# An audio tower on eight cores: the four-bit weights loaded in one transfer per unit instead of four

**Profiler page.** How to read it: one execution, slowest core, us unless ns; L and a number is a source line. 1 busy time by engine, 2 the same in 40 slices (tenths; PEclk the granted TensorE clock), 3 DMA queues, 4 the chain that set the end, 5 groups by cost and what they waited for, 6 DMA issues and landing times.

```text
span 118.6 us, 1670 instructions; the slowest of 8 cores (112.4 to 118.6 us)
## 1 busy us (share of the span) xinstructions
PE 91.1 (77%) x564; PEld 63.6 (54%) x564; DVE 70.3 (59%) x151; ACT 52.8 (45%) x81; POOL 38.4 (32%) x52
## 2 busy tenths in 40 slices
PE   6945997882999976324999990799644999959991
PEld 3332774652726423103597970796535586837890
DVE  0045832956708489507948999873699525574431
ACT  4138135026080065848395649416949603244200
POOL 8704006231002033374007145062546504017700
PEclk9995599998555897555599998559997699999999
DMA  2986999999999999999399999950000000000222
GB/s 72 191 201 200 250 265 295 299 184 246 222 204 230 218 242 288 173 225 209 95 210 196 277 213 224 219 107 0 0 0 0 0 6 0 0 3 0 77 89 88
DMA packets 14730, 17.84 MB, mean 150 GB/s; under 512 B 1441, under 2 KB 12449, under 8 KB 14722
## 3 DMA queue, kind: packets, MB, share of 16 engines
q1 hardware_dynamic: 14722, 17.74, 66.6%
HBM read 16.98 MB, written 0.75 MB: 150 GB/s over the span
## 4 chain that ended last, share of the span: by engine, by line
PE 34%; DMA 26%; SPq 15%; DVE 9%; ACT 6%; issue 6%; POOL 1%; DVEq 0%; ACTq 0%; POOLq 0%
DMA x_stage<-in_x_turned 13%; DMA w_stage<-in_Wqkv 13%; SPq L249 6%; PE acc L321 6%; PE acc L322 5%; PE acc L323 5%; PE unit_bank L477 4%; PE o_bank L424 3%; PE s_bank L412 3%; SPq L233 3%; SPq L228 2%; ACT v_diag L624 2%; SPq L229 2%; DVE k_diag L983 2%; DVE swapped L968 2%
## 5 line engine op out<-in xcount | busy, mean ns | idle before, releaser
L321 PE MATMUL acc<-weights,acts 128*128 128x512 f32 (+3 forms) x40 | 18.4, 460 | 6.2 <-DVE weights L918 1.9
L322 PE MATMUL acc<-weights,acts 128*128 128x512 f32 (+3 forms) x40 | 17.4, 436 | 0.0
L323 PE MATMUL acc<-weights,acts 128*128 128x512 f32 (+3 forms) x40 | 17.4, 434 | 0.0
L321 PEld LDWEIGHTS acc<-weights,acts 128*128 128x128 f32 (+2 forms) x40 | 8.5, 212 | 13.9 <-issue 6.5
L925 DVE SCALAR_TENSOR_TENSOR acts<-x_stage,columns,acts 128x368 fp32r<-128x368 f32 x8 | 5.2, 674 | 12.0 <-ACT acts L568 12.0
L323 PEld LDWEIGHTS acc<-weights,acts 128*128 128x128 f32 (+2 forms) x40 | 8.6, 216 | 2.2
L322 PEld LDWEIGHTS acc<-weights,acts 128*128 128x128 f32 (+2 forms) x40 | 8.6, 216 | 1.6
L766 POOL TENSOR_TENSOR qkv<-qkv,tables 128x368 f32<-128x368 f32 x5 | 5.4, 1085 | 12.1 <-DVE swapped L968 12.1
L321 PE MATMUL acc<-hT_hi,wqkv_hi 128*128 128x368 f32 x24 | 9.2, 384 | 0.1
L591 ACT ACTIVATE x_stage<-x_stage 128x1024 f32<-128x1024 f32 x6 | 6.0, 1044 | 6.5 <-DMA x_stage<-in_ffn_units 6.5
L568 ACT ACTIVATE acts<-x_stage,columns 128x368 fp32r<-128x368 f32 x8 | 4.6, 593 | 9.7 <-DMA x_stage<-in_x_turned 9.5
(11 more groups left out here) (132 smaller groups left out, 204.9 us busy)
## 6 DMA issues: line engine op xcount, KB each, us to landing
unit_stage<-in_ffn_units SPq DMA_DIRECT2D x12, 256.0 KB, 9.0
x_stage<-in_ffn_units SPq DMA_DIRECT2D x12, 256.0 KB, 6.9
row_stage<-in_ffn_units SPq DMA_DIRECT2D x8, 256.0 KB, 8.1
w_stage<-in_W SPq DMA_DIRECT2D x3, 512.0 KB, 12.9
w_stage<-in_Wqkv SPq DMA_DIRECT2D x3, 512.0 KB, 14.9
x_stage<-in_x_turned SPq DMA_DIRECT2D x3, 368.0 KB, 11.9
row_stage<-in_x_rows SPq DMA_DIRECT2D x2, 512.0 KB, 14.0
w_stage<-in_Wo SPq DMA_DIRECT2D x1, 1024.0 KB, 9.6
```

The source lines that it names most:

```text
L321: nc.tensor.matmul(bank, lh, rh, start=first, stop=False)
L322: nc.tensor.matmul(bank, lh, rl, start=False, stop=False)
L323: return nc.tensor.matmul(bank, ll, rh, start=False, stop=last)
```

**Timings so far.**

| what | value |
|---|---|
| time, median of 2 runs | 121.06 us (120.19 to 121.93) |
| the profiled execution | 120.4 us, span of its slowest core 118.6 us |
| spans of the eight cores | 112.4 to 118.6 us |
| busy: PE, DVE, ACT, POOL | 77%, 59%, 45%, 32% of the span |
| DMA | 17.84 MB, 14730 packets, of which 12449 from 512 B to 2 KB |
| the chain that ended last | PE 34%, DMA 26%, SyncE's queue 15%, DVE 9%, ACT 6% |
| issues of unit transfers (L249) | 32 of 256 KB each, 4.5 to 13.2 us to landing |

**Computes.**

```python
h = tok(x, W, b, g1, b1, g2, b2)       # norm of 1024, times W[1024, 512], norm of 512
h = h + attn(norm(h), Wq, bq, Wk, bk, Wv, bv, Wo, bo)
h = h + ffn(norm(h), ...)

def ffn(input, pweight, nweight, exps, mask_weight, scale, ...):    # pweight, nweight: [512 out, 512 in, 4 bits]
    mask = sigmoid(mask_weight)
    soft = sigmoid(pweight) - sigmoid(nweight)
    weight = einsum('oin,n->oi', soft, exps * mask) * scale[0]      # [512 out, 512 in]
    return einsum('bsi,oi->bso', input, weight) + bias
```

**Patch.** Before, a unit came in four transfers, one per bit, each into 32 partitions: partition 32n+i held bit n of the features i, i+32, i+64, i+96, positive and negative. After, a unit is one transfer of 1024 rows of 1 KB into all 128 partitions: partition 8f+c holds feature f of a group of 16, c being one of the eight pairs of sign and bit, and the eight groups stand side by side in the partition. The gate matrices follow that layout: the identity is multiplied by the gates of the eight pairs and summed over them, once for each of the two halves of a quadrant, into a matrix that GpSimd clears first. Tanh works on four pieces of 256 elements in each partition instead of on 1024 in a row. The bytes, the row length of 1 KB in HBM, the number of tanh instructions and of matmuls and their shapes, and the order of transfers stay.

```diff
-UNIT_LOADS = BITS
+COLS = 2 * BITS
+FEATS = P // COLS
+PAIR = Q // FEATS
...
-        unit_signs = [s[:, 0:2 * UNIT].rearrange("p (a b o) -> p a b o", a=2, o=UNIT_OUT) for s in slots]
+        unit_halves = [s[:, 0:2 * UNIT].rearrange("p (g i o) -> p i g o", i=PAIR, o=UNIT_OUT) for s in slots]
...
-        gate_sums = sb("gate_sums", [P, 2, Q])
+        gate_sums = sb("gate_sums", [P, PAIR, Q])
+        signed_gates, gate_terms = sb("signed_gates", [P, COLS]), sb("gate_terms", [P, FEATS, COLS])
...
-                bits = ffn_units[u].rearrange("(b i) (a n o) -> n i a b o", i=Q, a=2, n=BITS)
-                for n in range(BITS):
-                    sp.dma_start(unit_signs[u % UNIT_SLOTS][quadrant(n)], bits[n]).then_inc(unit_here[u], 16)
+                bits = ffn_units[u].rearrange("f (c o) -> (f c) o", o=UNIT_OUT).rearrange("(g p) o -> p g o", p=P)
+                slot = slots[u % UNIT_SLOTS][:, 0:2 * UNIT].rearrange("p (g o) -> p g o", o=UNIT_OUT)
+                sp.dma_start(slot, bits).then_inc(unit_here[u], 16)
...
-                pe.wait_ge(gate_sums_s, BITS + 1)
+                pe.wait_ge(gate_sums_s, PAIR)
...
-                for a in range(2):
-                    pe.wait_ge(unit_tanh, 2 * u + a + 1)
+                for i in range(PAIR):
+                    pe.wait_ge(unit_tanh, PAIR * u + i + 1)
                     for b in range(P // Q):
-                        mm = nc.tensor.matmul(unit_total[u % 2][quadrant(b), :], gate_sums[:, a, :],
-                                              unit_signs[u % UNIT_SLOTS][:, a, b, :], start=(a == 0), stop=(a == 1))
+                        mm = nc.tensor.matmul(unit_total[u % 2][quadrant(b), :], gate_sums[:, i, :],
+                                              unit_halves[u % UNIT_SLOTS][:, i, b, :], start=(i == 0), stop=(i == PAIR - 1))
...
-                act.wait_ge(unit_here[u], 16 * UNIT_LOADS)
-                t = unit_signs[u % UNIT_SLOTS][:, sign]
+                act.wait_ge(unit_here[u], 16)
+                t = unit_halves[u % UNIT_SLOTS][:, i]
                 nc.scalar.activation(t, t, ACT.Tanh, scale=0.5).then_inc(unit_tanh, 1)
...
+                nc.gpsimd.memset(gate_sums[:], 0.0).then_inc(zeroed, 1)
...
                 dve.wait_ge(gate_step, 3)
+                nc.vector.tensor_scalar(signed_gates[:, 0:BITS], gate, 1.0, None, ALU.mult).then_inc(gate_step, 1)
+                nc.vector.tensor_scalar(signed_gates[:, BITS:], gate, -1.0, None, ALU.mult).then_inc(gate_step, 1)
+                dve.wait_ge(gate_step, 5)
                 dve.wait_ge(ident_set, 1)
-                for n in range(BITS):
-                    rows = quadrant(n)
-                    nc.vector.tensor_scalar(gate_sums[rows, 0, :], ident[rows, rows], gate[rows, n:n + 1], None, ALU.mult).then_inc(gate_sums_s, 1)
-                dve.wait_ge(gate_sums_s, BITS)
-                nc.vector.tensor_scalar(gate_sums[:, 1, :], gate_sums[:, 0, :], -1.0, None, ALU.mult).then_inc(gate_sums_s, 1)
+                nc.vector.tensor_tensor(gate_terms[:], ident[:].rearrange("p (f c) -> p f c", c=COLS),
+                                        signed_gates[:].unsqueeze(1).broadcast_to([P, FEATS, COLS]), ALU.mult).then_inc(gate_step, 1)
+                dve.wait_ge(gate_step, 6)
+                dve.wait_ge(zeroed, ZEROED_GATES)
+                for i in range(PAIR):
+                    nc.vector.tensor_reduce(gate_sums[:, i, i * FEATS:(i + 1) * FEATS], gate_terms[:], AX_X, ALU.add).then_inc(gate_sums_s, 1)
```

More of the change, by code:

```diff
@@ L67 @@
 GATES = 3 * BITS + 2
-ZEROED_SLOTS, ZEROED_KEYS, ZEROED_VALUES, ZEROED_PROBS = 1, 3, 4, 5
+ZEROED_GATES, ZEROED_SLOTS, ZEROED_KEYS, ZEROED_VALUES, ZEROED_PROBS = 1, 2, 4, 5, 6
 def audio_tower(nc, x_turned_in, x_rows_in, W, Wqkv, Wo, ffn_units, b_in, rows_in, gates_in, columns_in,
@@ L585, in wqkv_high, with unit_tanhs @@
                 nc.scalar.activation(wqkv_hi[:, :, i * PIECE:(i + 1) * PIECE], wqkv_raw[i], ACT.Copy).then_inc(wqkv_hi_s, 1)
-            def unit_tanhs(u, sign):
-                act.wait_ge(unit_here[u], 16 * UNIT_LOADS)
-                t = unit_signs[u % UNIT_SLOTS][:, sign]
+            def unit_tanhs(u, i):
+                act.wait_ge(unit_here[u], 16)
+                t = unit_halves[u % UNIT_SLOTS][:, i]
                 nc.scalar.activation(t, t, ACT.Tanh, scale=0.5).then_inc(unit_tanh, 1)
```

**Forecast.** The prediction took the kernel to be bound by DMA up to 52 us, until Wqkv's first piece lands. Its sum was 121.1 - 0.7, so 120.4 us; it predicted 120.2 us, range 117.3 to 122.6.

**Effect.** Change in run time: -5.8%.

The kernel took 113.46 us (median of 11 runs, 111.77 to 115.58) against 120.51 us before (median of 10). The ratio is 0.942, 95% interval 0.931 to 0.954. The medians take all executions, the ratio only those in which no half of the chip ran at a lowered clock, and of the changed kernel these were two. Forecast was 120.2 us in a range of 117.3 to 122.6.

What follows compares the result with a forecast made beforehand.

Steps and rivals of the forecast that it cites:

- Until the first piece of `Wqkv` lands, the kernel is bound by DMA: Up to 52 us: SyncE's issues of units 1 and 2, then a 14.93 us wait for Wqkv, all sixteen engines busy.
- The issues saved on SyncE come to nothing, since the engines are full anyway: On SyncE, 24 of 32 issues go, about 3.5 us of the chain between 27.86 and 37.18 us; almost nothing gained at the end.
- The row length of 1 KB sets the rate, not the partitions: Loading before 52.3 us: 1 KB rows at 222 and 194 GB/s, longer rows at 293; row length stays.
- 3 MB gain 5%, 0.7 us: Units loaded ahead of Wqkv, 14 us at 222 GB/s: fewer transfers to begin and end, 0.7 us earlier at 52 us.
- The strongest way to faster: quadrants crowd the SBUF side, 3 MB gain 20%, 118.2 us: Unit loading: quadrant transfers crowd the SBUF side, 3 MB gain 20%, 118.2 us; faster by over 2% given 0.27.
- Behind `Wqkv` the loads are ahead of their use: ScalarE's waits after 52 us: 1.97 us for unit 3, none for unit 6 at 83.71 us; no gain counted there.
- The tanh, the matmuls and the gate instructions stay about equal: Compute on the units: tanh, matmuls and the few tiny gate instructions keep about their time, no term in the sum.

**Why the prediction was wrong.**

The main cause of the 7 us is a ceiling on transfers into 32 or 64 neighbouring partitions. A unit is one of the eight loads of 1 MB of four-bit weights. In stretches of 2 us at the end of the loading, with nothing else in flight, four transfers of a unit into quadrants (32 neighbours each) ran at 216 to 223 GB/s however the data was laid out, two into 64 neighbours each at 223 to 225; into all 128, or into 32 that were four apart, the same bytes in the same rows of 1 KB went beyond 300 GB/s. With only the cut into quadrants put back, in the new layout, the kernel took 121.58 us, and with the cut into four kept but every fourth partition taken 112.34 us, against 120.3 and 119.81 us of the kernel before. The run with every fourth partition read, in each transfer, the same rows of HBM as the kernel before.

The Trainium skill, SBUF — State Buffer, Door 1: The DMA port swizzle, states that a transfer's rate depends on how many of sixteen SBUF ports its partitions reach, that 0 to 31 reach eight, that 0 to 63 reach the same eight, and that eight ports end at about 218 GB/s. By that rule both the quadrants and the halves are held there. The traces agree that the two are held alike, at 216 to 223 and 223 to 225 GB/s, with halves worth under 1%. The measured ceiling lies about at the page's figure and somewhat above it: over all cores of the kernel before and of the new layout cut into quadrants and into halves, the last four microseconds until the engines run empty average 214 to 236 GB/s. The runs show the sets of partitions that are fast and slow; the ports themselves they don't show.

Point by point:

- *Until the first piece of `Wqkv` lands, the kernel is bound by DMA.* Right. On the cores' median that point moved by 5.0 us of the 5.8 us that the span did, and with units 0 to 2 alone loaded the new way the kernel took 113.72 us, against 113.46 with all eight. The waits that shrank were those for the units more than that for `Wqkv`: on core 0 before, ScalarE waited 1.99, 6.43 and 2.39 us for units 0, 1 and 2 and 0.20 us for `Wqkv`; after, 0.80, 4.03 and 1.50 us for the units and not at all for `Wqkv`.
- *The issues saved on SyncE come to nothing, since the engines are full anyway.* Right. With 32 issues of 256 KB into all partitions the kernel took 112.85 us, the whole gain with no issue saved.
- *The row length of 1 KB sets the rate, not the partitions.* This is the step that failed. It stood on two stretches of one core: 222 GB/s that I took for units, and 194 GB/s from 48 to 52.3 us that I took for `Wqkv` going into 128 partitions. But SyncE had issued unit 3's four quadrant transfers between 43.9 and 48.0 us and was issuing those of unit 4 from 48.1 us on, so that stretch could not be put down to `Wqkv` alone. Nor could the 293 GB/s of 18 to 24 us be put down to longer rows: the frames and `W`, issued just ahead, go into all or nearly all partitions, so row length and partitions changed at once. The trace of the kernel before has a stretch with one kind of transfer alone, which the prediction didn't use: the last two units, on core 0 at 222 and 216 GB/s in two stretches of 2 us. So flat a rate with the engines' share at 1.12 to 1.13 speaks for a ceiling. In the changed kernel rows of 1 KB moved at 314 GB/s from 32 to 38 us, so their length is not what held them to 222.
- *3 MB gain 5%, 0.7 us.* The term that was mis-sized by this. 3 MB take 14.3 us at 220 GB/s and 10.0 us at 314 GB/s, 4.3 us less, and 5.0 us were seen at that point.
- *The strongest way to faster: quadrants crowd the SBUF side, 3 MB gain 20%, 118.2 us.* This rival had the right mechanism, with too small a size. The 30% less time for 3 MB (14.3 to 10.0 us) stands against its 20%, and the packets of all transfers took 79.0 us of each engine before and 61.7 us after, 17.3 us less, and with only the cut into quadrants put back they took 78.2 us.
- *Behind `Wqkv` the loads are ahead of their use.* Right in the main, but unit 3 is not quite ahead. With units 3 to 7 in quadrants and units 0 to 2 loaded the new way, the slowest core took 113.72 us against 113.46, but the span of the middle core (the median of the eight) was 110.1 us against 108.9, and unit 3 was waited for by 1.46 to 3.15 us on the eight cores. So about 1.2 us of the gain come from behind `Wqkv`, which the forecast put at nothing.
- *The tanh, the matmuls and the gate instructions stay about equal.* Right within the noise: the new layout with quadrants took 121.58 us (118.97 to 124.59) against 120.3 us (118.16 to 122.75).

The other 2 us of the 7 (5.0 us are seen at `Wqkv`, 7.05 us in the time of the slowest core) can be placed by the spans of all executions, 20 of the kernel before on two chips and 12 of the changed one. The span of the middle core fell from 114.5 to 108.9 us, by 5.6 us. And the slowest core took 3.8 us longer than the middle one before and 2.6 us after, which adds 1.2 us. With all units loaded in quadrants in the new layout that lag was 4.5 us, in two halves 3.2, and with every fourth partition 2.0. So it tends to shrink with the faster loading; with 4 to 20 executions of each and lags of 0.8 to 7.7 us this is not firm, and why it shrinks stays open. The profiled execution of the kernel before is one case of such a lag: core 3 got its frames 3 to 6 us later than the others (the fifth block at 16.55 us against 12.1 to 13.4, the last two at 26.1 against 20.4 to 21.4) and ended last, at 118.6 us.

**What to carry to other kernels.**

Ask of a transfer which partitions it writes before how many transfers there are. With several loads queued one behind the other, cutting each load of 1 MB into four cost nothing as long as each piece was spread over 0 to 127 (112.85 and 112.34 us against 113.46), and cost the whole gain of 7 us where each went to 32 neighbours. If an operand has to sit in quadrants, lay its rows out so that every transfer crosses them all. And take the rate of a kind of transfer only from a stretch where it runs alone, above all when the engines are shown as full, since full engines moved 222 GB/s in one kernel and 314 in the other.

**What the runs showed of the hardware that I had not expected.**

- 64 neighbouring partitions are no faster than 32: 223 to 225 GB/s against 216 to 223 with nothing else in flight, 119.7 us (118.16 to 122.96) against 121.58 us (118.97 to 124.59) for the kernel.
- 32 partitions that are four apart served the kernel as well as 128: 112.34 us against 112.85 and 113.46, and 60.3 us of packets' time of an engine against 59.4 and 61.7. In the last unit they reached 317 GB/s.
- A busy share isn't work done. While the engines were held up, their share was higher (1.12 to 1.13) than when they moved 308 to 381 GB/s (1.02 to 1.08). The same 14722 packets took 79.0 us of an engine in the kernel before and 59.4 us in four transfers into all partitions, so what counts as busy must hold waiting too.
- Transfers of 256 KB, one behind the other in the queue, reached the rate of one of 1 MB. The Trainium skill, DMA: Bandwidth & Descriptors, Rules for kernel authors, asks for 128 partitions and at least 1 MiB in a transfer. Of the two, the runs here bear out the spread over the partitions (119.7 and 121.58 us without it), though 32 that were four apart did as well as 128; the size made no difference here (112.85 us in four pieces, 113.46 us in one).
